# A Mamba and mixture-of-experts block: the order of GpSimd's roots and scatters in a scan step

**Trace summary.** The page is one execution under the profiler, slowest core; times in us unless marked ns, Lnnn a source line. Parts: engine busy times, 40 slices in busy tenths (PEclk is TensorE's granted clock), DMA queues, the critical chain, the costliest instruction groups (busy, mean ns, idle before and its releaser), DMA issues. The chain is left out here.

```text
span 1306.7 us, 25622 instructions
## 1 busy us (share of the span) xinstructions
PE 1060.5 (81%) x6432; PEld 931.8 (71%) x6433; DVE 810.7 (62%) x2532; ACT 632.7 (48%) x1555; POOL 569.9 (44%) x509
## 2 busy tenths in 40 slices
PE   0599899788899798999889999407999999999800
PEld 0478788677788677788678788306988988889800
DVE  5767777657777748777767765373555555555434
ACT  2345455345555345555355454344555555555513
POOL 1034455134354224354233444253666666666621
PEclk9789999889999879999899999856999999999955
DMA  8001111000111001111000111374667777676573
GB/s 277 24 14 34 46 50 57 28 19 34 50 49 52 30 15 41 50 42 54 34 26 30 33 51 36 109 230 108 111 110 117 111 113 112 110 114 112 77 246 155
DMA packets 75405, 101.71 MB, mean 78 GB/s; under 512 B 10187, under 2 KB 61771, under 8 KB 75083
## 3 DMA queue, kind: packets, MB, share of 16 engines
q0 software_dynamic: 27008, 36.26, 16.4%
q1 hardware_dynamic: 47139, 60.00, 15.3%
q10 hardware_dynamic: 1152, 4.19, 0.8%
HBM read 49.02 MB, written 51.39 MB: 77 GB/s over the span
## 5 line engine op out<-in xcount | busy, mean ns | idle before, releaser
L1232 POOL DMA_INDIRECT sums<-yo,y_row x144 | 223.3, 1551 | 135.6 <-DMA sums<-yo,y_row 57.2
L1253 PE MATMUL bank<-we,xT 128*128 x864 | 180.0, 344 | 6.0 <-issue 3.0
L484 POOL DMA_INDIRECT x_rows<-x,sloti x128 | 144.2, 1127 | 91.5 <-DVE sloti L975 56.2
L1253 PEld LDWEIGHTS bank<-we,xT 128*128 128x128 f32 x864 | 138.3, 190 | 22.0 <-issue 11.7
L1435 DVE TENSOR_TENSOR hbe<-gse,bank 128x176 f32<-128x176 f32 x144 | 48.7, 338 | 166.0 <-ACT gse L1339 166.0
L1253 PE MATMUL bank<-we,hTe 88*128 x864 | 138.4, 296 | 4.2 <-ACT hTe L1334 4.2
L759 ACT COPY hT<-bank 88x256 f32<-88x256 f32 x128 | 47.2, 369 | 178.0 <-PE bank L567 178.0
L575 PE MATMUL bank<-sdn,hT 88*128 88x256 f32 x512 | 131.7, 384 | 0.0
L1253 PEld LDWEIGHTS bank<-we,hTe 88*128 88x128 f32 x864 | 112.2, 190 | 6.5 <-issue 6.5
L478 POOL TENSOR_TENSOR y<-y,xD 128x512 f32<-128x512 f32 x28 | 35.5, 1268 | 181.6 <-DVE y L1020 135.1
L512 PE MATMUL bank<-sup,x1T 128*128 128x352 f32 x512 | 113.6, 344 | 0.0
(11 more groups left out here) (212 smaller groups left out, 2521.0 us busy)
## 6 DMA issues: line engine op xcount, KB each, us to landing
xr<-x_rows SPq DMA_DIRECT2D x144, 132.5 KB, 2.4
raw_e<-in_up SPq DMA_DIRECT2D x16, 352.0 KB
uTb<-in_uT SPq DMA_DIRECT2D x8, 512.0 KB, 4.1
sums<-padrow SPq DMA_DIRECT2D x1, 4096.0 KB, 20.3
ut<-in_u SPq DMA_DIRECT2D x32, 128.0 KB, 2.1
sums<-acc SPq DMA_DIRECT2D x32, 128.0 KB, 1.7
ya<-sums SPq DMA_DIRECT2D x8, 512.0 KB, 6.7
yb<-sums SPq DMA_DIRECT2D x8, 512.0 KB, 7.6
```

Of the source, the lines that this page charges most:

```text
L484: pool.indirect_dma_start(kept.x_rows, bass.IndirectOffsetOnAxis(ap=sloti[:, (c - 1) % 2, j:j + 1].bitcast(U32), axis=0), x1[:, (c - 1) % ...
L1232: pool.indirect_dma_start(kept.sums[k % 2], bass.IndirectOffsetOnAxis(ap=y_row[:, r:r + 1].bitcast(U32), axis=0), yo[:, k % YO], None, com ...
L1253: return pe.matmul(out, x[:, a, j * P:(j + 1) * P], we[0:rows, b, bass.ds(at_col + j * width, width)], **flags)
```

**Starting point.**

| | before |
|---|---|
| median of 3 runs | 1300.55 us |
| the profiled execution's own time | 1308.62 us |
| its span in the trace | 1306.7 us |
| PE busy | 1060.5 us, 81% |
| DVE busy | 810.7 us, 62% |
| ACT busy | 632.7 us, 48% |
| POOL busy | 569.9 us, 44% |
| the 128 scatters (L484) on POOL | 144.2 us, 1127 ns each |
| mean granted TensorE clock | 0.918 |

**Reference program.**

```python
zxbcdt = einsum('bld,ed->ble', u, W_in)            # z, x, B, C, dt
xBC = silu(causal_conv4(xBC) + conv_b)
state = dA_t * state + x_t * (dt_t * B_t)          # scan over the sequence
y = C_t . state + x * D
yg = y * silu(z)
yn = yg * rsqrt(mean(yg * yg) + EPS) * norm_w      # first root
x1 = layernorm(u + yn @ W_out.T)                   # second root
shared = (silu_and_mul(x1 @ shared_gate_up.T) @ shared_down.T) * sigmoid(x1 @ sgate.T)
topk_w, topk_ids = top_k(softmax(x1 @ gate_w.T), 4)    # 16 experts
out = layernorm(x1 + shared + sum over the 4 experts of topk_w * expert(x1))
```

**Modification.** In each step POOL now makes the two roots of chunk c ahead of the four scatters of chunk c-1. In step 8, which has no roots, nothing changes. No instruction is added or removed, and the other engines' programs are as they were.

```diff
                             pool.wait_ge(yg_ready, met(b * CH + c))
                             pool.tensor_tensor(y2[:], y1[:], xD[:], ALU.add).then_inc(y2_ready, 1)
+                        if c < CH:
+                            pool.wait_ge(ss_ready, met(b * CH + c + 1))
+                            waits_end(pool)
+                            own.done(pool.tensor_scalar(msq[:], ss[:], 1.0 / DI, EPS, ALU.mult, ALU.add))
+                            pool.tensor_tensor(rms[:], msq[:], half[:], ALU.pow).then_inc(rms_ready, 1)
+
+                            pool.wait_ge(var_ready, met(b * CH + c + 1))
+                            pool.tensor_tensor(rstd[:], vare[:], half[:], ALU.pow).then_inc(std_ready, 1)
                         if c:
                             pool.wait_ge(slot_ready, met(b * CH + c))
                             waits_end(pool)
                             for j in range(TOPK):
                                 pool.indirect_dma_start(
                                     kept.x_rows,
                                     bass.IndirectOffsetOnAxis(ap=sloti[:, (c - 1) % 2, j:j + 1].bitcast(U32), axis=0),
                                     x1[:, (c - 1) % 2], None).then_inc(scattered[(c - 1) % 2], 16)
-                        if c < CH:
-                            pool.wait_ge(ss_ready, met(b * CH + c + 1))
-                            waits_end(pool)
-                            own.done(pool.tensor_scalar(msq[:], ss[:], 1.0 / DI, EPS, ALU.mult, ALU.add))
-                            pool.tensor_tensor(rms[:], msq[:], half[:], ALU.pow).then_inc(rms_ready, 1)
-
-                            pool.wait_ge(var_ready, met(b * CH + c + 1))
-                            pool.tensor_tensor(rstd[:], vare[:], half[:], ALU.pow).then_inc(std_ready, 1)
```

**Forecast.** The prediction took TensorE to set most of the scan step's length. Three gains of about 0.7 us and up to 0.7 us from x1 summed to 2 to 3 us, giving 1298.5 us, range 1290 to 1307.

**After the run.** Change in run time: +1.6%.

The changed kernel takes 1325.83 us (median of 5 runs, 1324.3 to 1329.56), against 1301.78 us for the kernel before on the same occasions. The ratio is 1.0164, 95% interval 1.0137 to 1.0191: slower, by about 21 us (the two medians taken alone differ by 24). The forecast was 1298.5 us with a range to 1307.

A forecast was written before the change was run, and what follows sets the result against it.

The forecast's parts named there:

- TensorE sets the step's length: In the scan, TensorE mostly sets the step's length; it waits only 6.7 us, seven times, for x1.
- VectorE's wait for the root is mostly not on the path: In the scan, VectorE waits 34.2 us for the root rms, mostly idle time of an engine that is not the bottleneck.
- The forecast gain: In the last batch's last steps, earlier roots give 3 times about 0.7 us, faster x1 up to 0.7; sum 2 to 3.
- xs and xD, pushed back by the scatters, still come in time: In a short step, xD ends at 768.1, TensorE takes xs at 769.05 and the sum y2 begins just after.
- two-deep buffers let the later scatters go unfelt: The buffers of x1 and slots are two deep, so a scatter half a step later holds nobody.
- about 1 to 2 us of slack is left even in the shortest steps: After scatters of 6.1 us push xs and xD, about 1 to 2 us remains before TensorE takes xs and y2 begins.
- The strongest way to the other side: xs and xD hold VectorE's router operations: 0.5 us in 28 steps, 14 us, 1314 us; slower by over 0.5%: chance 0.12.

**Why the prediction was wrong.**

The prediction said 1298.5 us, range 1290 to 1307; measured were 1325.83 us, a ratio of 1.0164 (1.0137 to 1.0191). The main cause is that POOL's two products of a step, xs and xD, now run beside VectorE's router operations in the short steps. The cast of the four chosen experts' indices, 0.17 us, is held until the products end and takes 1.42 to 2.3 us in 15 of the 16 short steps (steps 4 to 7 of each batch of eight). The mask of chosen experts then misses the moment at which TensorE takes it. TensorE's weight loads wait 27.5 us and its matmuls 11.5 us for the mask, against 2.9 and 2.0 us before.

- **That TensorE sets the step's length, and VectorE's wait for the root is mostly not on the path: right.** The wait went from 34.2 to 28.3 us and bought little. With the roots early and each chunk's scatters put behind the next step's two products, that wait was 28.3 us too and the kernel took 1304.41 us against 1307.04, ratio 0.9983 (0.9961 to 1.0005). The forecast gain, 0.7 us from earlier roots in each of three steps and up to 0.7 us from a faster `x1`, is neither proved nor excluded by that time. The traces show it once: for one `x1` of the last batch TensorE waited 0.23 us instead of 1.63; its other waits for `x1` there stayed at 0.23 us and about 1.0 us.
- **That xs and xD, pushed back by the scatters, still come in time for TensorE's state product and for y2: right.** With xD left out and xs just as late, the kernel took 1306.82 us against 1307.04. In step 6 of the changed kernel's third batch xD ended at 609.76 us, and the sum y2 began at 612.86 because it waited for VectorE's part of it.
- **That two-deep buffers let the later scatters go unfelt: right.** With the scatters later still in every step (behind the next products) the ratio was 0.9983, and with the change in step 7 alone 1.0001.
- **That about 1 to 2 us of slack is left even in the shortest steps, so that the push costs nothing: this step failed.** It measured the slack of xs and xD by who reads them, and its sum put what they do to the engine beside them at nothing. The products have a slack of their own, but the router's path had only 1.07 us in a short step (the mask ended at 593.28, TensorE took it at 594.35), and the hold put it back by about 2 us. The kernel before already showed such a hold, `x` taking 1.12 us beside xs against 0.41 us a step earlier:

```profile
759.94 0.41 DVE L1067 TENSOR_SCALAR x<-res,mv,rstd 128x256 f32<-128x256 f32 x1 [0.66 <-POOL rstd L496]
...
779.70 1.04 POOL L467 TENSOR_TENSOR xs<-xtok,din 128x512 f32<-128x512 f32 x1
779.77 1.12 DVE L1067 TENSOR_SCALAR x<-res,mv,rstd 128x256 f32<-128x256 f32 x1 [0.66 <-POOL rstd L496]
```

The prediction counted it as a gain of 0.7 us where the products left, and only in its rival as a cost where they went.
- **The strongest way to the other side, 1314 us by xs and xD holding the router's operations, was the right mechanism with the wrong size and a chance of 0.12.** It reckoned 0.5 us in each of 28 steps. The traces show 0.6 to 1.0 us in 13 of the 16 short steps, and nothing in the long ones: in seven of these 12 the cast took 0.75 to 0.92 us in place of 0.17, which is within the slack. That 14 us lies nearer to the measured 21 is no merit of its sum: part of the 21 us lies outside the steps (below).

The cost is a threshold and not a sum of holds. Two runs that put the products beside the router in the kernel before, by a wait on POOL, made the mask late by 1.1 us and by 0.75 us in most short steps; the ratios were 1.0015 (0.9989 to 1.0040) and 1.0033 (1.0006 to 1.0059). What the second lost lies in its trace in the few steps whose mask was later still: 1.58 us late, TensorE took it 0.59 us later and the step grew by 0.7 us. The change made in steps 3 to 6 alone, which holds the casts of the short steps alone, gave the whole loss: 1.0163 (1.0116 to 1.0210). A useless operation of 1.92 us on VectorE ahead of the cast in the short steps, with POOL's program as before, gave 1.0141 (1.0086 to 1.0195). So a late mask suffices for the loss; POOL's order is only how it came about. In one short step, the sixth of the last batch, the products came behind the mask instead and held the next operation on the slots, `osl`, for 1.56 us in place of 0.22 to 0.23. That step took 19.97 us, and 19.31 us in the kernel with the scatters behind the products, both at a granted clock of 1.00; that this hold is the cause is read from the trace and was not tested.

On the hold: a cast of 128x4 elements from SBUF to SBUF began 0.07 us after xs and ended when xD did, 2.01 us later. The page "SBUF — State Buffer" of the Trainium skill (section "SBUF: two separate sides") says that VectorE and GpSimd have one pair of SBUF ports in common, locked by whichever instruction starts first for its whole length, when VectorE runs in a two-port mode or reads two SBUF inputs while GpSimd's instruction reads SBUF. The traces agree: the cast and the copy were held to a product's end (the cast past xs, to the end of xD), `osl` with its two SBUF inputs too, and VectorE's M, with two SBUF inputs, took 2.04 us for two beside xD and 1.36 us in the same step of the changed kernel, away from it. In which mode the cast ran, no trace shows.

What stays open is why a part of the 21 us lies elsewhere. The changed kernel's trace is 20.9 us longer. The short steps hold 11.9 us of it, the three turns from one batch to the next 7.2 us, the long steps 0.1 us and what follows the scan's last root 3.0 us; the first root came 1.3 us earlier. The largest turn is the second, in the windows view (start:end length, busy us of each engine, granted clock, DMA share, GB/s), before and then after:

```profile
428.70:476.56 47.86, 36.65 (x179) 30.95 (x178) 27.34 (x74) 19.05 (x39) 8.50 (x10) 0.79 0.07 25
```

```profile
437.50:489.30 51.80, 40.99 (x180) 34.67 (x179) 27.13 (x74) 19.28 (x40) 12.43 (x13) 0.74 0.10 33
```

The granted clock, 1 for 2.4 GHz and 0.5 for 1.2 GHz, fell from 0.79 to 0.74 and TensorE was busy 4.3 us longer for the same matmuls. In the first turn the clock fell from 0.82 to 0.79; in the third it was 0.88 in both. Behind the last root it was 0.86 before and 0.85 after, and TensorE was busy 4.2 us longer for the same 2365 matmuls. But the turns vary without the change: all three together were 4.7 us longer than before in the trace of the kernel with the scatters behind the products, which lost no time by its timed runs, and 0.7 us longer in the one with the useless operation, whose short steps were 20.1 us longer. In that trace the low clock fell into short steps instead: the granted clock was 0.92 or 0.93 in five of them, and in one in each of the traces of the kernel before and the changed one. Whether more waiting makes the clock fall oftener, or one trace each shows chance, wasn't separated.

**What to carry to other kernels.**

When an operation is moved in time on GpSimd, ask not only who waits for it and what slack that has, but which VectorE operations will run beside it. Here a cast and a copy of four columns from SBUF to SBUF waited to the end of a product of 1.05 us, and so did operations with two SBUF inputs. Then compare the hold with the slack of that neighbour's own reader; here a hold below it was free, and above it the step paid the rest. If one row of the profile shows such a hold, price it at the new place as well as at the old one.

**What the runs showed of the hardware that was not expected.**

A hold of VectorE can span two GpSimd operations in a row or end between them. In the changed kernel the cast began 0.67 us after xs in step 5 of the third batch and was held through xs and xD:

```profile
586.65 1.05 POOL L467 TENSOR_TENSOR xs<-xtok,din 128x512 f32<-128x512 f32 x1
586.76 0.18 DVE L949 MAX8 top<-lg 128x8 f32<-128x16 f32 x1
586.97 0.15 DVE L950 TENSOR_SCALAR negm<-top 128x1 f32<-128x1 f32 x1
...
587.32 1.42 DVE L952 CAST chf<-topi 128x4 f32<-128x4 uint32 x1
587.65 1.05 POOL L470 TENSOR_TENSOR xD<-xtok,dsk 128x512 f32<-128x512 f32 x1
```

In the kernel whose products waited for the logits it began 0.62 us after xs and was free when xs ended (0.45 us); the next copy was then held by xD. What decides between the two wasn't found. The fence also shows that the maximum and an operation on a single column ran beside xs at their usual 0.18 and 0.15 us. The scatters held VectorE far less. With the scatters put behind the next step's products, the cast of the indices took 0.17 us in all 23 steps in which it lay beside one, and the product that writes the four weights took 0.41 to 0.47 us in place of 0.23 in 15 of the 32 steps.
